# First attention group's operands, the routing weights and the routed row numbers are brought and computed within the routed expert stage

## The edit

Operand set 0, the second v set and the semaphores of the loads move to memory that lives through the whole kernel, in part that of buffers of `front` (`k_op0`, `q_op0` share with `qk_out`, `v_op01` with `v_out`; `wts` with `logits`). The issue of a group's loads becomes a function of one load, `load_operand`, and the routed stage issues the 15 of group 0 one per tile from tile 16. GpSimd sets the constant rows of `q_op0` after tiles 8 and 10 and computes the row numbers in tiles 32 to 39. VectorE computes the weights in lumps after tiles 32, 40, 42, 44 and 46, with the Exp on ScalarE in tile 36. In `attend` only the sets 1 and 2 are prepared.

```diff
+LOADS = 15
+def load_operand(sp, keep, scratch, k_op, q_op, v_op, g, u, i):
+    b, hg = g // (H // GH), g % (H // GH)
+    qk, ali = scratch["qk"], scratch["ali"]
+    x = i % 2
+    if i < 12:
+        op, base, row, hl = ((k_op, 0, 0, 0), (k_op, 0, HD, 0), (k_op, 0, 2 * HD + 2, 1),
+                             (q_op, D, 0, 0), (q_op, D, HD, 1), (q_op, D, 2 * HD + 2, 0))[i // 2]
+        src = (qk[hl][ds(hg * (GH * HD) + base, GH * HD), ds(b * S, S)]
+               .rearrange("(p x d) t -> x d p t", p=GH // 2, x=2))
+        r = 64 * x + row
+        sp.dma_start(op[r:r + HD].bitcast(F32), src[x]).then_inc(keep["k_in"][u], 16)
+    elif i < 14:
+        al = ali[ds(hg * GH, GH)].rearrange("(p x) a t -> x a p t", x=2)
+        r = 64 * x + 2 * HD
+        sp.dma_start(k_op[r:r + 2].bitcast(F32), al[x]).then_inc(keep["k_in"][u], 16)
+    else:
+        sp.dma_start(v_op[:], scratch["v"][ds(b * S, S), ds(hg * (GH * VW), GH * VW)]
+                     .rearrange("(k p) c -> p k c", p=P)).then_inc(keep["v_in"][u], 16)
+def load_ones(sp, scratch, k_op, x, landed):
+    row = 64 * x + S2_ROWS - 1
+    sp.dma_start(k_op[row:row + 1].bitcast(F32),
+                 scratch["ali"][H:H + 1, 0:1].to_broadcast([1, GH // 2, S])).then_inc(landed, 16)
...
 experts, SyncE, step(j):
+                if j == ASIDE:                       # ASIDE, WEIGHTS = 8, 32
+                    for sem_, value in keep["landed"]["rest"]:
+                        eng.wait_ge(sem_, value)
+                    for x in range(2):
+                        load_ones(eng, scratch, k_op0, x, keep["ones0_in"])
+                if ASIDE + 8 <= j < ASIDE + 8 + LOADS:
+                    if j == ASIDE + 8:
+                        eng.wait_ge(keep["q0_set"], 2)
+                    load_operand(eng, keep, scratch, k_op0, q_op0, v_op0, 0, 0, j - (ASIDE + 8))
 experts, GpSimd, step(j), after the gather:
+                if j in (ASIDE, ASIDE + 2):
+                    r = 64 * ((j - ASIDE) // 2) + 32
+                    g.memset(q_op0[r:r + 32].bitcast(F32), 1.0).then_inc(keep["q0_set"], 1)
+                if WEIGHTS <= j < WEIGHTS + E:
+                    e = j - WEIGHTS
+                    rows.link(g.tensor_scalar(of_e[:], pick[:], float(e - E), keep["back"][:, e:e + 1],
+                                              ALU.is_equal, ALU.mult))
+                    rows.link(g.tensor_tensor(slot[:], slot[:], of_e[:], ALU.add))
 experts, ScalarE, step(j), before the Silu:
+                if j == WEIGHTS + 4:
+                    act.wait_ge(s["sub_ok"], 1)
+                    a.activation(ex[:], ex[:], ACT.Exp).then_inc(s["ex_ok"], 1)
 experts, VectorE, step(j), after h_sb:
+                if j == WEIGHTS:
+                    for sem_, value in keep["landed"]["rest"]:
+                        dve.wait_ge(sem_, value)
+                    largest()
+                if j == WEIGHTS + 8:
+                    softmax()
+                if j in (WEIGHTS + 10, WEIGHTS + 12):
+                    weight_of((j - WEIGHTS - 10) // 2)
+                if j == WEIGHTS + 14:
+                    scale_weights()
 attend, SyncE:
-            for sem_, value in keep["landed"]["rest"]:
-                sp.wait_ge(sem_, value)
-            for i in range(NB_OP):
-                sp.wait_ge(s["init"], NB_OP)
+            for i in range(1, NB_OP):
                 for x in range(2):
...
+                    load_ones(sp, scratch, k_op[i], x, s["ones_in"])
...
-            load(0, 0)
+            sp.wait_ge(s["init"], 1)
             load(1, 1)
             send_max(0, 0, 0, 0)
...
+                    else:
+                        sp.wait_ge(s["init"], NB_OP - 1)
                     load((g + 2) % GROUPS, (u + 2) % 3)
 attend, GpSimd, VectorE and ScalarE: the row numbers, the weights and their Exp are taken out;
 GpSimd sets the constant rows of q_op[1] and q_op[2] only
 attend, TensorE:
-            pe.wait_ge(s["ones_in"], 16 * 2 * NB_OP)
+            pe.wait_ge(keep["ones0_in"], 32)
             pe.wait_ge(k_in[0], 16 * K_LOAD)
-            pe.wait_ge(s["init"], NB_OP)
```

## The program it belongs to

```python
def reference(x, W_kqv, gate_w, w_gate, w_up, w_down, sw_gate, sw_up, sw_down):
    # x: [8, 1024, 256] f32, 16 heads of 16, 8 experts of width 352, top 2
    xn = _layernorm(x)
    k, q, v = split(xn @ W_kqv.T)                        # each to [8, 16 heads, 1024, 16]
    rel = pos[None, :] - pos[:, None]
    score = einsum('bhsd,bhnd->bhsn', q, k) / 16 + alibi_slopes[:, None, None] * rel
    attn = einsum('bhsn,bhnd->bhsd', softmax(score), v)
    scores = softmax(xn @ gate_w.T)                      # [8192, 8]
    topk_w, topk_i = top_k(scores, 2)
    topk_w = topk_w / (topk_w.sum(-1) + 1e-20) * 2.5
    combine = zeros((T, E)).at[arange(T)[:, None], topk_i].set(topk_w)
    g = silu(einsum('td,edf->etf', xn, w_gate)) * einsum('td,edf->etf', xn, w_up)
    y = einsum('te,etd->td', combine, einsum('etf,efd->etd', g, w_down))
    shared = (silu(xn @ sw_gate) * (xn @ sw_up)) @ sw_down
    return x + attn + y + shared
```

## Where the time went without the edit

| | before |
|---|---|
| time, median of 3 | 2511.07 us |
| profiled execution, time | 2507.22 us |
| its span | 2505.4 us |
| PE (TensorE) busy | 2393.8 us, 96% |
| DVE (VectorE) busy | 1912.8 us, 76% |
| ACT (ScalarE) busy | 1559.5 us, 62% |
| POOL (GpSimd) busy | 779.8 us, 31% |
| mean granted clock of TensorE | 0.975 of full speed |
| routed stage, last tile copied | 1097.40 us from the span's start |
| v_op<-v_scratch, issue to landing | 10.0 us |

### Profiler output for the unedited kernel

One profiled execution on the slowest core, in us unless ns is written; L12 is line 12 of the kernel. 1 busy time (PEld: TensorE's weight loads), 2 busy tenths in 40 slices (PEclk: granted clock), 3 DMA queues, 4 the chain that ended last, 5 costly groups with the idle time before them and its releaser, 6 DMA issues.

```text
span 2505.4 us, 53355 instructions
## 1 busy us (share of the span) xinstructions
PE 2393.8 (96%) x19286; PEld 1475.1 (59%) x19286; DVE 1912.8 (76%) x2905; ACT 1559.5 (62%) x3210; POOL 779.8 (31%) x901
## 2 busy tenths in 40 slices
PE   6999999994999999947999999999999999999998
PEld 5888888884999999942333333333333333333333
DVE  5666666656555555549999999999999999999994
ACT  3333333334333333312888888888888888888888
POOL 2222222224222222240113333333333333333333
PEclk9999999996999999976999999999999999999999
DMA  6999877771222222235252534353535343525321
GB/s 186 181 160 175 170 131 143 138 118 32 74 76 73 77 74 76 71 61 93 49 83 59 95 61 95 61 95 61 95 61 95 62 96 61 95 62 96 62 61 42
DMA packets 177923, 229.03 MB, mean 91 GB/s; under 512 B 42828, under 2 KB 127436, under 8 KB 177656
## 3 DMA queue, kind: packets, MB, share of 16 engines
q1 hardware_dynamic: 153048, 172.02, 36.3%
q0 software_dynamic: 22448, 50.56, 8.5%
q10 hardware_dynamic: 2176, 3.02, 0.3%
HBM read 131.47 MB, written 93.66 MB: 90 GB/s over the span
## 4 chain that ended last, share of the span: by engine, by line
PE 52%; DVE 1%; DMA 1%; SPq 0%; ACT 0%; issue 0%; POOLq 0%; POOL 0%
PE p_o L1349 23%; PE p L1339 19%; PE p L1326 8%; PE p L1359 1%; DVE part L1177 1%; PE p L1332 1%; DMA q_op<-m_row 0%; DMA k_op<-ali_scratch 0%; POOLq L1078 0%; POOL q_op L1077 0%; SPq L1026 0%; ACT probs L1301 0%; SPq L1013 0%; ACT o_sb L1289 0%; SPq L1039 0%
## 5 line engine op out<-in xcount | busy, mean ns | idle before, releaser
L1177 DVE TENSOR_REDUCE part<-p 128x2 f32<-128x1024 f32 x1024 | 1243.2, 1221 | 89.9 <-PE p L1326 82.6
L1301 ACT ACTIVATE probs<-p 128x512 f32<-128x512 f32 x2048 | 1112.7, 597 | 162.8 <-PE p L1339 137.4
L1326 PE MATMUL p<-k_op,q_op 50*128 50x512 f32 x2048 | 759.2, 461 | 43.3 <-DMA k_op<-ali_scratch 32.3
L1339 PE MATMUL p<-q_op,k_op 51*128 51x512 f32 x2048 | 757.8, 452 | 1.2 <-DMA q_op<-m_row 0.4
L1349 PE MATMUL p_o<-probs,v_op 128*32 128x256 f32 x8192 | 655.0, 391 | 4.4 <-ACT o_sb L1289 0.8
L1339 PEld LDWEIGHTS p<-q_op,k_op 51*128 51x128 f32 x2048 | 310.7, 185 | 418.2 <-ACT probs L1301 374.5
L1349 PEld LDWEIGHTS p_o<-probs,v_op 128*32 128x32 f32 x8192 | 163.0, 108 | 359.4 <-ACT probs L1301 306.3
L1326 PEld LDWEIGHTS p<-k_op,q_op 50*128 50x128 f32 x2048 | 303.8, 188 | 58.6 <-issue 32.5
L1105 POOL TENSOR_TENSOR att<-o_t,rec 128x256 f32<-128x256 f32 x63 | 39.0, 618 | 825.4 <-DVE rec L1195 825.4
L751 POOL DMA_INDIRECT xe<-xn_scratch,ids x135 | 143.5, 1063 | 370.7 <-DMA ids<-lists_scratch 368.5
L830 ACT ACTIVATE gated_e<-p_gate 128x352 f32<-128x352 f32 x135 | 62.6, 464 | 192.6 <-PE p_gate L771 192.6
(11 more groups left out here) (173 smaller groups left out, 4044.4 us busy)
## 6 DMA issues: line engine op xcount, KB each, us to landing
qk_scratch<-qk_out SPq DMA_DIRECT2D x64, 512.0 KB, 12.7
k_op<-qk_scratch SPq DMA_DIRECT2D x192, 128.0 KB
q_op<-qk_scratch SPq DMA_DIRECT2D x192, 128.0 KB
yr_scratch<-y SPq DMA_DIRECT2D x135, 128.0 KB, 1.7
v_scratch<-v_out SPq DMA_DIRECT2D x16, 1024.0 KB, 13.2
v_op<-v_scratch SPq DMA_DIRECT2D x32, 512.0 KB, 10.0
x<-in_x SPq DMA_DIRECT2D x16, 512.0 KB, 4.3
xn_scratch<-xn SPq DMA_DIRECT2D x16, 512.0 KB
```

Of the source, the lines that this page charges most:

```text
L1177: v.tensor_reduce(part[c_ % 2][:, kh, :, qb], p1[use % 2][:], AX.X, ALU.max, negate=True).then_inc(s["s1_read"], 1)
L1301: a.activation(probs[kb % 4][:, h], p2[use % 3][:], ACT.Exp).then_inc(s["s2_read"], 1)
L1326: return t.matmul(p1[use % 2][:, x], q_op[u][lo:lo + S1_ROWS, pair, q0:q0 + P], k_op[u][lo:lo + S1_ROWS, pair, kh * 512:(kh + 1) * 512], s ...
L1339: t.matmul(p2[use % 3][:], k_op[u][lo:lo + S2_ROWS, pair, kb * P:(kb + 1) * P], q_op[u][lo:lo + S2_ROWS, pair, half * HQ:(half + 1) * HQ], ...
```

## Expected

The prediction took the start-up of attention to bound the kernel at the seam, VectorE's maxima setting the pace afterwards. It summed 2511.1 - 29.4 (start-up) + 3 (side work) - 1 (clock) = 2483.7 us, range 2478 to 2490.

## Timing with the edit

Change in run time: -1.1%.

The changed kernel takes 2485.3 us (median of 4 runs, 2484.07 to 2487.58) against 2510.54 us for the kernel before in the same comparison (4 runs). The ratio is 0.9892, 95% interval 0.9873 to 0.9912: 25.2 us less. The profiled execution took 2484.07 us, with a span of 2482.3 us, 23.1 us less than the span before.

What follows compares the result with a forecast made beforehand.

Steps and rivals of the forecast that it cites:

- The 29.4 us: At the seam, TensorE can start at about 1100.3 instead of 1129.7, so 29.4 us go.
- The weights add no second gain: At the seam, weights on VectorE (passes of 0.69 us) were partly beside the loads, so moving them adds no second gain.
- The later start: Behind the seam, the second group's loads have about 30 us to land, so the later start moves forward whole.
- the price of the side work: In the routed stage, where TensorE is busy 349.23 of 350 us, the added work was charged 3 us together.
- The 15 loads: In the routed stage, one load per tile of some 3.6 us, DMA engines busy 0.26: expected to be absorbed.
- The Exp: On ScalarE in the routed stage, 3.2 us against 1.40 idle, so one stall of 1 to 2 us.
- The four later lumps of VectorE: In the routed stage, lumps of 1.4 to 2.2 us push xet_lo by about 1 us, mostly within its slack.
- The clock: After the maxima, where the clock stands at 0.50, its earlier rise was counted as 1 us of gain.
- The way to the other side: Routed stage: 15 loads each delay the next tile's rows 3 us, losing 45 us, kernel about 2527 us; slower 0.02.

## Review

### Why the prediction was right, and which term was off

**The main cause.** The kernel became 25.2 us faster (2510.5 to 2485.3 us, ratio 0.9892, 0.9873 to 0.9912) because the serial start-up of attention left the path. Before, TensorE sat idle for 32.31 us at the seam between the stages; after, for 2.94 us. The 29.4 us of this difference were worked out ahead from the trace and measured as 29.37 us.

**What the 29.4 us consist of.** With the loads alone put back at the start of attention, the idle time was 17.04 us: 14.1 us of the gain belong to the loads, and 15.3 us to all else that was moved. The timeline of the kernel before says what that is: the memsets and constant rows that the loads had waited behind. The stage opens at 1100.11, the constant rows are issued from 1111.48, when the third memset is done, and the first load at 1115.18, 15.1 us into the stage. (A kernel with these alone put back was not run.)

```profile
1100.11 3.63 POOL L1077 MEMSET q_op<- 32x2048 f32 x2 [17.75 <-POOLq L665]
...
1111.48 3.66 SPq L1013 DMA_DIRECT2D k_op<-ali_scratch  x6
1115.18 2.73 SPq L1026 DMA_DIRECT2D k_op<-qk_scratch  x6
```

**"The weights add no second gain" was right for the sum and wrong as a statement about the parts.** The prediction had the routing weights partly beside the loads. In the kernel before they took 10.4 us on VectorE and were done at 1110.54, ahead of the first load's issue at 1115.18: they lay in the shadow of the memsets. Once memsets and loads were gone, they would have been the next wall: with the weights alone put back, the first product came 10.4 us into the stage instead of 0.2 us and the kernel took 2496.6 us. So by the trace of the kernel before, moving the weights by themselves would gain nothing there (that was not run), while together with the rest it is worth 10.2 us at the seam.

**The later start did move forward whole.** The prediction held that the whole stretch behind the seam would only move forward. The 36.8 us in which VectorE reduces the row maxima of the first attention group are unchanged (36.76 us before and after), so the second group's loads landed in time; the first score product of the changed kernel waits for VectorE, not for a load.

**The term that was off: the price of the side work.** The prediction charged 3 us for what was put into the routed stage. The attention stage began 6.0 us later: in tiles 15 to 50 the stage took 7.7 us above its 3.55 us per tile, against 0.2 us before, the untouched tiles behind them were 2.5 us faster, and the last tile, at half clock, cost 0.9 us more. The 2.5 us are luck: 2.3 of them come from one stall for gathered rows, at tile 112, which every kernel here has and which took 3.9 us before and 1.7 us after; in the execution before, half the full clock for some 3 us followed the wait. The windows there (granted clock: third number from the end):

```profile
1008.00:1009.50 1.50, 0.00 (x0) 0.00 (x0) 0.00 (x0) 0.22 (x1) 0.00 (x0) 1.00 0.38 110
...
1011.00:1012.00 1.00, 1.00 (x6) 1.00 (x6) 0.28 (x1) 0.00 (x0) 0.94 (x1) 0.50 0.00 0
...
1014.00:1016.00 2.00, 2.00 (x16) 1.98 (x15) 1.05 (x3) 0.59 (x3) 0.00 (x0) 1.00 0.22 66
```

The parts of the 7.7 us:
- The 15 loads were expected to be absorbed, because the DMA engines were busy 0.26. They cost 4 to 5 us: with the loads alone taken out, tiles 15 to 50 took 3.7 instead of 7.7 us above the pace, and step by step it is 5 us. Fourteen loads of k and q: 2.3 us (1.6 to 3.1 us in the four traces that have them); with the loads alone taken out of the stage 0.2 us remained. The one v load of 512 KB: the stall at tile 32, 2.8 us in its stretch, with the first lump in it (the first of five batches of passes on VectorE that compute the weights); with the v load alone moved to the attention stage that stretch cost 0.0 us, and with the weights alone moved back 1.1 us. A mean share of 0.26 says little here: the index loads (2.3 us each as a median) and gathers (2.9 us) of a tile are small, and the ones behind the v load took 6.2 us each. TensorE had been free for the gathered rows after 4.5 us.
- The Exp was priced well: 1 to 2 us expected, 1.1 us measured, and 0.0 us in that stretch once it was taken out. Two table loads of 1.28 us and 0.63 us of Exp meet 1.4 us of idle time of ScalarE.
- The four later lumps of VectorE and the end of the row numbers cost 1.4 us more than the same tiles before. With the weights alone moved back the stretch still took 1.0 us above the pace, and with the row numbers alone moved back 0.3 us, so the lumps may be nearly free, as the prediction had it; one trace each doesn't show it.

The Trainium skill, in "ScalarE: Activation LUTs", section "What ACT_TABLE_LOAD costs", gives about 1283 ns for the load and about 1380 ns for a drain with each switch. The trace agrees with the first number (1.28 us twice). The drain doesn't show here: the Exp ends at 741.65 us, the second load starts at 741.67, and the gate starts at 742.96 as the load ends.

**The clock.** 1 us of gain was counted for an earlier return of TensorE's full clock. It did not come: the clock was back 9.2 us after the first score product, against some 7.3 us before, and the first output of the first group came 0.9 us later behind the first product. Over the rest of the kernel 0.3 us of that remain. The windows of the kernel before, where the first score product starts at 1166.44 (granted clock: third number from the end):

```profile
1171.68:1173.68 2.00, 2.00 (x12) 0.60 (x12) 0.81 (x1) 1.08 (x2) 0.00 (x0) 0.50 0.01 3
1173.68:1175.68 2.00, 2.00 (x24) 0.79 (x21) 1.56 (x2) 1.25 (x3) 0.00 (x0) 0.97 0.01 1
```

**The sum.** Forecast -29.4 + 3 - 1 = -27.4 us. In the profiled executions it was -29.4 + 6.0 + 0.3 = -23.1 us; the medians differ by 25.2 us, since the profiled execution of the kernel before (2507.22 us) was faster than every timed run of it (2509.58 us and up). The forecast lost 3.0 us on the side work and 1.3 us on the clock, and came as near as it did (2483.7 against 2485.3 us) in part by luck: without the milder stall at tile 112 the later start would have been 5.3 us above the 3 us charged, and the difference of the medians happened to be 2.1 us larger than that of the profiled executions. The way to the other side, 3 us of delay for every load (45 us), had a mechanism that does occur and a size far too large: only the v load, one in 15, made a tile more than 1 us late.

**What stays open.** What sets the moment of the clock's return was not settled. With the v load alone moved, the clock was back 19.5 us after the first score product instead of 9.2 us, and this took back the 2.6 us won in the routed stage (2488.6 us). The traces show TensorE busy in the same way up to there. The later v load isn't needed for a late return: the kernels with the weights alone and with the row numbers alone moved back left the v load in the routed stage, and their clock came back after some 18 and 20 us. With the row numbers back, one of six runs of the same kernel took 2482.73 us and the other five 2491.51 to 2495.76 us, a gap wider than the 4.5 to 5.4 us that the clock's return explains; only a slower one was traced, so what made it isn't shown. The Trainium skill, in "TensorE: Matmul & The Clock Gate", Part 1, says that the number of matmuls at the lower clock at a kernel's start varies between runs of the same kernel with the phase of the hardware's monitor. The traces here are of different kernels and of the middle of a run, so they can't test that sentence; that the same products ran at half clock for 7.3, 9.2 and 19.5 us fits it.

### What to carry to other kernels

A seam between stages is priced by its chain, and every link hidden beneath the longest must leave with it: here loads (14.1 us) stood behind memsets (15.3 us with the constant rows), and the weights, hidden beside them, would have kept 10.2 us of the 29.4. Work moved beneath a stage with a saturated engine isn't free, even where the engine that does it has idle time: look for the small transfers with latency on the path that share the queues, and send a large load where nothing waits for small ones (sending it in pieces may do as well; that was not tried). Where two kernels differ by a few microseconds, compare stretches of the trace, since the moment at which the clock comes back alone moved the time by 4.5 us.

### What the runs showed of the hardware

- The granted clock came back at quite different moments in the same sequence of products: 7.3, 9.2 and 19.5 us after the first score product, worth 4.5 us of time between the last two. The traced kernels differ in what they do ahead of these products, and what sets the moment stays open.
- Behind a load of 512 KB an index load of 0.5 KB and a gather took 6.2 us each, where the medians were 2.3 and 2.9 us, with the DMA engines busy only 0.28 over the stage. With that load alone moved away, the stall that they made was gone.
- The loads of the first attention group needed 14.3 to 14.5 us from the first issue to the first product at either place at the seam, behind the memsets or ahead of them, although the 14 issues take only 6.1 us.
- A wait of TensorE of about 2 us was followed by a fall of the clock in one execution and not in another: after 2.1 us at tile 112 of the kernel before the granted clock was 0.50 (1011 to 1013 us) and back at 1.00 from 1014 us on; after 2.2 us at the same tile of the kernel with the row numbers back it stayed at 1.00. The tile came 3.9 us late in the first and 3.1 us late in the second.
